# Softmax bases read an item ahead, a second bank for the turn in the second graph layer, and the tail's weights in another order

**Profile.** One profiled execution on the slowest core, in us unless ns is written; L12 is line 12 of the kernel. 1 busy time (PEld: TensorE's weight loads), 2 busy tenths in 40 slices (PEclk: granted clock), 3 DMA queues, 4 the chain that ended last, 5 costly groups with the idle time before them and its releaser, 6 DMA issues. The chain is left out here.

```text
span 3927.6 us, 78659 instructions
## 1 busy us (share of the span) xinstructions
PE 3716.2 (95%) x20989; PEld 3132.5 (80%) x20989; DVE 2506.0 (64%) x7794; ACT 2058.8 (52%) x5159; POOL 968.9 (25%) x1354
## 2 busy tenths in 40 slices
PE   4899999999979999999999899999996999999997
PEld 2799999999869999999999766666664777777775
DVE  9777766666455555555555488888884566666665
ACT  5566666666444444444444466666663434434442
POOL 2233331000022222222222233333332122222221
PEclk9999999999979999999999999999997999999998
DMA  2444333333222222222222244444444323233321
GB/s 72 135 156 140 129 135 140 132 136 134 95 92 84 85 87 85 85 87 87 86 87 87 77 125 133 133 135 134 135 134 119 97 86 107 89 103 96 96 85 36
DMA packets 236783, 419.87 MB, mean 107 GB/s; under 512 B 34619, under 2 KB 116667, under 8 KB 236747
## 3 DMA queue, kind: packets, MB, share of 16 engines
q1 hardware_dynamic: 188986, 291.82, 23.4%
q10 hardware_dynamic: 25936, 86.13, 5.5%
q0 software_dynamic: 21824, 41.50, 3.7%
HBM read 254.25 MB, written 188.37 MB: 113 GB/s over the span
## 5 line engine op out<-in xcount | busy, mean ns | idle before, releaser
L1351 PE MATMUL ps_h<-w_high,features_t_parts 128*128 128x346 f32 (+2 forms) x5120 | 1500.2, 351 | 18.6 <-DVE features_t_parts L1214 18.6
L1351 PEld LDWEIGHTS ps_h<-w_high,features_t_parts 128*128 128x128 f32 x5120 | 920.5, 188 | 121.4 <-issue 81.0
L1351 PE MATMUL ps_h<-w_low,features_t_parts 128*128 128x346 f32 (+2 forms) x2560 | 868.9, 339 | 0.0
L1124 ACT ACTIVATE features_t<-ps_t,bias_c 128x128 f32<-128x128 f32 x1296 | 370.6, 369 | 294.0 <-PE ps_t L1345 284.6
L1351 PEld LDWEIGHTS ps_h<-w_low,features_t_parts 128*128 128x128 f32 x2560 | 484.9, 189 | 10.8
L813 PE MATMUL ps_h<-w,x_norm_t 128*128 128x346 f32 x2844 | 467.7, 322 | 1.6 <-DVE x_norm_t L703 1.6
L813 PEld LDWEIGHTS ps_h<-w,x_norm_t 128*128 128x128 f32 x2844 | 459.3, 190 | 8.4 <-issue 1.9
L1066 POOL TENSOR_TENSOR features_t_parts<-features_t,features_t_parts 128x512 fp32r<-128x512 f32 x160 | 204.5, 1278 | 1007.0 <-ACT features_t_parts L1131 1007.0
L1110 ACT ACTIVATE weights_steep<-ps_b,exponent_shifts 128x64 f32<-128x64 f32 x656 | 215.3, 328 | 410.1 <-DVE exponents L1234 410.1
L1221 DVE TENSOR_REDUCE edge_max<-ps_b 128x4 f32<-128x256 f32 x164 | 69.7, 425 | 349.4 <-PE ps_b L1321 349.4
L1259 DVE SCALAR_TENSOR_TENSOR state<-state,base_scale,ps_a 128x256 f32<-128x256 f32 x648 | 267.3, 474 | 8.9 <-PE ps_a L1337 3.6
(11 more groups left out here) (352 smaller groups left out, 6219.9 us busy)
## 6 DMA issues: line engine op xcount, KB each, us to landing
state<-h_table SPq DMA_DIRECT2D x166, 520.0 KB, 3.6
h_table<-next_rows SPq DMA_DIRECT2D x80, 520.0 KB, 2.7
h_table<-h_rows ACTq DMA_DIRECT2D x79, 520.0 KB
g_xn_t<-x_norm_t_parts SPq DMA_DIRECT2D x80, 512.0 KB, 6.2
x_norm_t_parts<-x_norm_t ACTq DMA_DIRECT2D x79, 512.0 KB, 3.5
x_sum_rows<-x_sums SPq DMA_DIRECT2D x82, 256.0 KB
gnn_out<-next_rows SPq DMA_DIRECT2D x80, 256.0 KB, 2.0
x_sums<-stage SPq DMA_DIRECT2D x79, 256.0 KB, 3.0
```

The lines of the kernel that those rows point to most:

```text
L1124: last = e.activation(ff[:, j, b * P:(b + 1) * P], pst[:, b * P:(b + 1) * P], ACT.Relu, bias=bcol[:, 4 * j + b:4 * j + b + 1])
L1351: last = e.matmul(out, ft[:, p, a, k * P:(k + 1) * P], (wh, wl)[b][:, k, c0:c1], start=(k == 0 and n == 0), stop=(k == KH - 1 and n == 2))
```

**Starting point.**

| what | value |
|---|---|
| time, median of 3 | 3927.76 us (3927.38 to 3928.06) |
| the profiled execution's own time | 3929.19 us |
| its span | 3927.6 us |
| TensorE busy | 3716.2 us, 95% |
| VectorE busy | 2506.0 us, 64% |
| ScalarE busy | 2058.8 us, 52% |
| GpSimd busy | 968.9 us, 25% |
| TensorE busy in 1000 to 1800 us (first graph layer) | 767.6 of 800 us |
| TensorE busy in 2300 to 2700 us (second graph layer) | 389.1 of 400 us |
| TensorE busy in 2950 to 3000 us, and its granted clock | 33.0 of 50 us, 0.80 |
| TensorE busy in 3000 to 3100 us, and its granted clock | 74.8 of 100 us, 0.84 |

**Computes.**

```python
def gat_conv(x, src, dst, W, a_src, a_dst, bias):
    h = (x @ W).reshape(n, H, C)
    al_s = jnp.einsum('nhc,hc->nh', h, a_src)
    al_d = jnp.einsum('nhc,hc->nh', h, a_dst)
    e = jax.nn.leaky_relu(al_s[src] + al_d[dst], NEG_SLOPE)
    emax = jax.ops.segment_max(e, dst, num_segments=n)
    w = jnp.exp(e - emax[dst])
    denom = jax.ops.segment_sum(w, dst, num_segments=n)
    alpha = w / denom[dst]
    out = jax.ops.segment_sum(h[src] * alpha[:, :, None], dst, num_segments=n)
    return out.reshape(n, H * C) + bias
...
    h = jax.nn.relu(gat_conv(x, src, dst, W1, a_src1, a_dst1, b1))
    h = jax.nn.relu(gat_conv(h, src, dst, W2, a_src2, a_dst2, b2))
    return h @ Wfc + bfc
...
    kv = jnp.einsum('bhnd,bhne->bhde', k, v)
    out = jnp.einsum('bhnd,bhde->bhne', q, kv)
    out = out / (normalizer[..., None] + EPS_NORM)
    out = out @ out_w.T + out_b
...
    xn = _layernorm(x, axis=-1)
    x = x + gnn(xn) + mix(xn)
    x = x + experts(_layernorm(x, axis=-1))
```

**Patch.** In the graph layers VectorE reads the base of item i + 3 between the combine and the weights of item i + 2, where it read that of item i + 2 at the item's start; two bases instead of one are carried over the loop's back edge. In the second layer the second half of a turn goes to a bank of its own (ps_h2, which that layer did not use), and both halves are turned one after the other, ahead of products 5, 6 and 7. In the tail's weights the head mask is made first, the masked k-v product and its turn come ahead of the turns of out_w, ScalarE makes the high parts of the experts' weights, and VectorE takes the mix products before the experts' weights; the first group's turned rows are loaded at the end of that block's weight loads and no longer in the next block, in a buffer that now lives over both.

```diff
@@ -972,6 +972,8 @@
              "first_ready second_ready h0_done h1_done h2_done h0_taken h1_taken h2_taken den_ready index_ready n_ready neg_ready node_ready b_dve ended pool_apart pe_apart w_whole w_hi w_lo b_in coming_in").split()
     S = {n: sem(n) for n in names}
     last_done = S["h2_done" if first else "h0_done"]
+
+    turned_in = (pst, pst if first else psh2)
     gathered, loaded, h_out = ([sem(f"{n}{p}_") for p in range(2)] for n in ("gathered", "loaded", "rows_out"))
     tab, res = table.ap(), result.ap()
     half_rows = tab.rearrange("n (a b) -> (n a) b", a=2)
@@ -1121,7 +1123,7 @@
             e.wait_ge(S["turned"], n + 1)
             e.wait_ge(S[("first_ready", "second_ready")[j]], i + 1)
             for b in range(4):
-                last = e.activation(ff[:, j, b * P:(b + 1) * P], pst[:, b * P:(b + 1) * P], ACT.Relu,
+                last = e.activation(ff[:, j, b * P:(b + 1) * P], turned_in[j][:, b * P:(b + 1) * P], ACT.Relu,
                                     bias=bcol[:, 4 * j + b:4 * j + b + 1])
             last.then_inc(S["f_ready"], 1)
 
@@ -1267,7 +1269,7 @@
 
         weights_low(0, 1)
         prepare(0, 0, 0)
-        base = [base_of(e, i) for i in range(2)]
+        base = [base_of(e, i) for i in range(3)]
         softmax_exponents(0, 0, 0, base[0])
         weights_low(2, 3)
         softmax_weights(0, 0, base[0])
@@ -1280,27 +1282,30 @@
         weights_low(6, 7)
         start = c.n - before
 
-        carried = e.alloc_register(f"carried_base{layer}")
-        e.reg_mov(carried, base[1])
+        carried = [e.alloc_register(f"carried_base{layer}_{k}") for k in range(2)]
+        for k in range(2):
+            e.reg_mov(carried[k], base[1 + k])
         n = pairs(e)
         with e.Fori(0, n) as tt:
             it = e.snap(tt)
             c.base, c.n = e.snap(it * start + (start + before)), 0
             for p in range(2):
                 i = e.snap(it * 2 + p)
-                base = [base[1] if p else e.snap(carried, min_val=0, max_val=3 * ROW), base_of(e, i + 2)]
+                base = base[1:] if p else [e.snap(r, min_val=0, max_val=3 * ROW) for r in carried]
                 first_low(i, p)
                 prepare(i + 2, it + 1, p)
                 if not first:
                     summed(i, it, 1 - p)
                 softmax_exponents(i + 2, it + 1, p, base[1])
                 combine(i + 1, 1 - p, base[0])
+                base.append(base_of(e, i + 3))
                 softmax_weights(i + 2, p, base[1])
                 if first:
                     t = tile_of(e, i)
                     e.wait_ge(h_out[p], it * 16 + 16)
                     e.tensor_copy(ho[:, p, DEN:ROW], K["den0"][:, bass.ds(t, 1)].to_broadcast([P, HEADS])).then_inc(S["den_ready"], 1)
-            e.reg_mov(carried, base[1])
+            for k in range(2):
+                e.reg_mov(carried[k], base[1 + k])
             assert c.n == start, (c.n, start)
         if not first:
             summed(e.snap(n * 2), n, 1)
@@ -1339,10 +1344,11 @@
 
         def turn(i, p, j):
             e.wait_ge(S["combined"], i + 2)
-            e.wait_ge(S["f_ready"], i * 2 + j + 1)
+
+            e.wait_ge(S["f_ready"], i * 2 + j + 1 if first or (isinstance(i, int) and i == 0) else i * 2 + j)
             for b in range(4):
                 k = 4 * j + b
-                last = e.transpose(pst[:, b * P:(b + 1) * P], state[:, 2 + p, chunk_at(k):chunk_at(k) + P], K["ident"][:, :])
+                last = e.transpose(turned_in[j][:, b * P:(b + 1) * P], state[:, 2 + p, chunk_at(k):chunk_at(k) + P], K["ident"][:, :])
             last.then_inc(S["turned"], 1)
 
         def product(out, p, ks, c0, c1):
@@ -1393,9 +1399,8 @@
                 else:
                     product(h0[:, :], p, (4,), 0, D)
                     turn(i + 1, 1 - p, 0)
-                    product(h0[:, :], p, (5, 6), 0, D)
                     turn(i + 1, 1 - p, 1)
-                    product(h0[:, :], p, (7,), 0, D).then_inc(S["h0_done"], 1)
+                    product(h0[:, :], p, (5, 6, 7), 0, D).then_inc(S["h0_done"], 1)
 
 
 
@@ -1413,13 +1418,25 @@
                  b2=sb("expert_b2", [GROWS, D], f32r), ks=sb("ksum_by_head", [P, KD, 32]),
                  br=sb("router_b_rep", [P, GT, NE]), b1=sb("expert_b1_c", [P, 2]), sel=sb("expert_rows", [GROWS, 2 * P], f32r),
                  head=sb("head_rows", [P, D], f32r), part=sb("low_rows", [P, 1]),
-                 tri=sb("earlier_b", [P, P], bf16), one=sb("ones_bf", [P, P], bf16), i8=sb("iota_8", [P, NE]))
+                 tri=sb("earlier_b", [P, P], bf16), one=sb("ones_bf", [P, P], bf16), i8=sb("iota_8", [P, NE]),
+                 xt=sb("g_xn_t", [P, 2, KD, GT * P], f32r))
+        sem = semaphores(nc, st)
+
+        T["turned_in"] = sem("t_turned_in")
         with ExitStack() as prep:
-            tail_weights(nc, K, prep, T, out_w, Wr, br, fW1, fb1, fW2, fb2)
-        tail_groups(nc, K, st, T, wq, out, dram)
-
-
-def tail_weights(nc, K, st, T, out_w, Wr, br, fW1, fb1, fW2, fb2):
+            tail_weights(nc, K, prep, T, out_w, Wr, br, fW1, fb1, fW2, fb2, dram)
+        tail_groups(nc, K, st, sem, T, wq, out, dram)
+
+
+def load_turned(e, T, dram, g, last):
+
+    for j in range(GT):
+        row = (NT - 1) * P if last and j >= NT - (NG - 1) * GT else g * GT * P + j * P
+        e.dma_start(T["xt"][:, :, :, j * P:(j + 1) * P].bitcast(f32),
+                    dram["xtt"].ap()[bass.ds(row, P), :].rearrange("p (a k n) -> p a k n", a=2, k=KD)).then_inc(T["turned_in"], 16)
+
+
+def tail_weights(nc, K, st, T, out_w, Wr, br, fW1, fb1, fW2, fb2, dram):
     def sb(name, shape, dt=f32):
         return st.enter_context(nc.sbuf_tensor(name, shape, dt))
 
...
@@ -1453,6 +1470,7 @@
         e.dma_start(wrs[:, :, :], Wr.rearrange("(k p) e -> p k e", p=P)).then_inc(rest_in, 16)
         for r in (0, 32, 64):
             e.dma_start(b2s[r:r + NE, :], fb2).then_inc(rest_in, 16)
+        load_turned(e, T, dram, 0, False)
         e.wait_ge(rest_in, 144)
 
     @block.scalar
@@ -1460,17 +1478,23 @@
         e.dma_start(brs[:, :], br.rearrange("(o c) -> o c", o=1).to_broadcast([P, NE])).then_inc(act_in, 16)
         e.dma_start(T["b1"][:, :], fb1.rearrange("e f -> (e f)").rearrange("(k p) -> p k", p=P), allow_slow_non_contiguous=True)\
          .then_inc(act_in, 16)
+        e.wait_ge(turned, 1)
+        e.activation(kvt[:, :, :], pst[0][:, :].rearrange("p (k d) -> p k d", k=KD), ACT.Copy).then_inc(taken, 1)
         for k in range(KD):
-            e.wait_ge(turned, k + 1)
-            e.activation(owt[:, k, :], pst[k % 2][:, :], ACT.Copy).then_inc(taken, 1)
-        e.wait_ge(turned, KD + 1)
-        e.activation(kvt[:, :, :], pst[0][:, :].rearrange("p (k d) -> p k d", k=KD), ACT.Copy).then_inc(taken, 1)
+            e.wait_ge(turned, k + 2)
+            e.activation(owt[:, k, :], pst[(k + 1) % 2][:, :], ACT.Copy).then_inc(taken, 1)
+        e.wait_ge(rest_in, 144)
+        e.activation(T["w1"][:, 0, :, :], w1s[:, :, :], ACT.Copy).then_inc(w_hi, 1)
+        e.activation(T["w2"][:, 0, :, :], w2s[:, :, :], ACT.Copy).then_inc(w_hi, 1)
         e.wait_ge(act_in, 32)
 
     @block.gpsimd
     def _(e):
         c = Chain(e, pool)
-        c.mark(e.memset(bm[:, :], 0.0))
+        c.link(e.memset(bm[:, :], 0.0))
+        c.link(e.memset(bm[0:64, 0:64], 1.0))
+        e.memset(bm[64:P, 64:P], 1.0).then_inc(head_mask, 1)
+        e.wait_ge(head_mask, 1)
         c.mark(e.memset(sels[:, :], 0.0))
         c.mark(e.memset(heads[:, :], 0.0))
         c.mark(e.memset(lows[:, :], 0.0))
...
@@ -1500,20 +1520,19 @@
 
     @block.tensor
     def _(e):
-        e.wait_ge(ow_in, 16)
-        for k in range(KD):
-            if k >= 2:
-                e.wait_ge(taken, k - 1)
-            for j in range(4):
-                last = e.transpose(pst[k % 2][:, j * P:(j + 1) * P], ow[:, j, k * P:(k + 1) * P], K["ident"][:, :])
-            last.then_inc(turned, 1)
         e.wait_ge(kv_masked, 1)
-        e.wait_ge(taken, KD)
         for k in range(KD):
             last = e.transpose(pst[0][:, k * P:(k + 1) * P], kvm[:, k, :], K["ident"][:, :])
         last.then_inc(turned, 1)
-        e.wait_ge(taken, KD + 1)
+        e.wait_ge(ow_in, 16)
         for k in range(KD):
+            if k:
+                e.wait_ge(taken, k)
+            for j in range(4):
+                last = e.transpose(pst[(k + 1) % 2][:, j * P:(j + 1) * P], ow[:, j, k * P:(k + 1) * P], K["ident"][:, :])
+            last.then_inc(turned, 1)
+        for k in range(KD):
+            e.wait_ge(taken, k + 2)
             if k >= 2:
                 e.wait_ge(p_taken, k - 1)
             e.matmul(psm[k % 2][:, :], kvt[:, k, :], owt[:, k, :], start=True, stop=True).then_inc(products, 1)
@@ -1521,48 +1540,49 @@
     @block.vector
     def _(e):
         c = Chain(e, dv)
-        e.wait_ge(mask, 1)
+        e.wait_ge(head_mask, 1)
+        e.tensor_tensor(kvm[:, :, :], K["kv"][:, :, 0:P], bm[:, :].unsqueeze(1).to_broadcast([P, KD, P]), ALU.mult)\
```

(56 more changed lines are left out.)

**Effect.** Run time went down by 1.0%.

The changed kernel took 3889.24 us (median of 4, 3884.96 to 3890.62) where the kernel before took 3927.91 us in the same comparison; the ratio is 0.9898, 95% interval 0.9881 to 0.9915. That is 38.7 us less. The profiled execution took 3890.62 us with a span of 3889.0 us.

A forecast was written before the change was run, and what follows sets the result against it. The prediction took the second layer's items to be bound mainly by the chain from turn over ScalarE and GpSimd to combine, little by TensorE's waits: 3927.8 - 16 (second layer) - 12 (tail) = 3900 us, 8 in 10 between 3888 and 3913.

The forecast's parts named there:

- The first layer would stay: First graph layer: it has no such TensorE wait for VectorE's first low half, so its time should not change.
- The base read costs TensorE 0.48 us in every pair of items: Second layer, loop's back edge: TensorE waits 0.48 us per pair for VectorE; moving the base load should end most of it.
- Little of TensorE's waits is the item's bound: Second layer: ending the waits gains only about 0.3 us a pair at the back edge, 0.08 us an item for turns.
- The base's term: Second layer, back edge: reading the base later gains about 0.3 us in each of 40 pairs.
- The two parts add up: Second layer: the gains of base and turns were summed, 40 x 0.3 + 80 x 0.08 = 18 us, rounded to 16.
- other waits: Second layer: what other waits take back, for which 18 us was rounded down to 16 us.
- The tail, 12 us: Between second layer and tail's first query: earlier loads and shorter VectorE weight work start the query near 3005.5, 12 us sooner.
- the change of blocks: Tail, between VectorE's last weight and the first query: the block's change was set at about 1 us.
- The other side, 3938 us: Both layers: moved base load delays the alphas, 160 items lose 0.15 us or more, outweighing the tail; slower had chance 0.02.

**Why the prediction was off by 11 us, and where it was right.**

The change made the kernel 38.7 us faster, from 3927.91 to 3889.24 us. The forecast was 28 us, 3900 us, with 8 chances in 10 for 3888 to 3913 us, so the measured time is just inside that range. The main cause of the measured gain is the second graph layer, whose items went from 8.85 us on average (9.11 and 8.59 us in turn) to 8.47 us, 29.1 us in the trace. Two things had held them: TensorE's wait of 0.48 us for VectorE at the loop's back edge, and a chain from one turn over ScalarE, GpSimd and VectorE to the next, which is now 0.2 us shorter. In kernels with the tail's change in all of them (3917.20 us with neither of the layer's parts), reading the base after the combine gave 14.8 us, the turns 7.3 us, and both 28.0 us, where 16 us were forecast for both. The tail gave 10.8 us where 12 us were forecast.

**The first layer would stay.** It did: the second layer's first matmul starts at 2248.83 us, 2248.68 before.

**The base read costs TensorE 0.48 us in every pair of items.** Right, with its cause. With the read put back alone the kernel took 3909.92 us and TensorE waited 19.0 us in 35 times for VectorE's first low half; with the read an item ahead but still at the item's start it took 3908.64 us. It is its place on VectorE, ahead of the first low half at the loop's back edge.

**Little of TensorE's waits is the item's bound: 0.3 us a pair for the base, 0.08 us an item for the turns.** This is the step that failed, by its sizes, above all that of the turns. The chain was right: turn, ScalarE, GpSimd's subtraction, VectorE's operation that waits for it, combine, next turn. With GpSimd's subtraction left out, the kernel with the base ahead and the turns as before fell from 3902.42 to 3888.94 us and its item from 8.65 to 8.47 us. What was mis-sized is what the turns do to that chain. The forecast took 0.09 us at most, the gap between ScalarE's high part and the second half, and set 0.08 us an item, 6 us in all. The rows show 0.22 us: the subtraction starts 4.47 us after the first turn, where it starts 4.69 us after it with the base ahead alone. Most of that comes from ScalarE, where the second half starts 0.54 us after the high part and no longer 0.72 us: two operations that need not wait for each other overlap. With the base ahead, the turns were worth 13.2 us (3902.42 to 3889.24). Of these the second bank gave 3.0 us (3899.41 us with two banks and the turn in its old place) and the turns side by side 10.2 us. The base's term, 12 us, was small too. The forecast took the 0.3 us by which the combine follows the subtraction later in the back-edge item; another 0.16 us lay between the combine's end and the next turn (0.30 us there, 0.14 us with the base ahead). The base alone shortened the pair from 17.70 to 17.30 us and gave 14.8 us.

**The two parts add up.** They do not, and the forecast, which added 12 and 6 us and then took 2 us off for other waits, had the sign of the correction the wrong way round. At the back edge the item was held by TensorE's wait, 9.11 us, and the chain stood 0.46 us behind at 8.65 us. The base alone brings it down to the chain; the other item went from 8.59 to 8.65 us, for a reason that the runs do not show. The turns alone shorten the chain, of which the back-edge item sees little while TensorE waits: with them alone it took 9.07 us in place of 9.11, and the other item 8.47 in place of 8.59. Only with both is every item at 8.47 us, TensorE's own pace. That this is the floor is shown by the changed kernel without the subtraction: 3889.97 us, no faster. TensorE's busy time did not show it: with the base ahead alone, at 8.65 us an item, TensorE counts as busy in all of the 600.00 us from 2300 to 2900 us too.

**The tail, 12 us.** Nearly: with the tail's change alone the kernel took 3917.20 us, 10.8 us less. In the changed kernel's trace VectorE's string of weights takes 10.8 us in place of 14.8 and begins 0.6 us later, so it ends 3.4 us sooner after the last product (28.7 in place of 32.1 us; forecast 3.1), and the wait for the loads is gone. The term that was too small is the change of blocks: about 1 us was set, and it is 3.0 us from the last weight to the first query, 1.9 us without work on VectorE and then three fills of 0.9 us in all on which the query waits. The load's 7 us had hidden them, but the trace before showed them. The split of the 10.8 us between the new order and the early load was read from the trace and not run apart.

**The other side, 3938 us.** The fear was that the base read in its new place holds the chain to the alphas by 0.15 us or more in each of 160 items. It did not: VectorE still waits 0.3 us there for ScalarE's exponentials in each item, and the first layer ends where it did. (160 times 0.15 us against the tail's 12 us would give 3940 us rather than 3938.)

**What to carry to other kernels.**

Where a stage's items alternate between two durations, each has its own bound: price a change for each kind of item and against the next bound behind. Where two parts lift different bounds, both together can give more than the sum of each alone, here 28.0 us against 14.8 and 7.3. When a chain of engines sets the pace, follow it over all its links with the times between starts; a bank or an order that spares one engine its wait can move the links behind it, as it did GpSimd's here. And a scalar that is read into a register is best read where its engine has slack, behind the work that others wait for, and not at the head of a loop.

**What the runs showed of the hardware.**

A VectorE operation on four numbers per partition took 0.17 us alone and 0.75 us when it started within GpSimd's subtraction of 1.28 us, and it ended with it; a maximum of two SBUF inputs did the same as a copy (0.74 us). In the kernel with that maximum, VectorE's reduction from PSUM, started at 2612.55 beside the subtraction of 2612.57, kept its 0.42 us. With the subtraction gone the operation fell to 0.17 us. Within GpSimd's TENSOR_SCALAR of 0.69 us an operation of the same size with two SBUF inputs took 0.16 us, so by the recorded spans not every GpSimd instruction holds VectorE up.

A single read of a number into a register on VectorE, at the head of a loop, made its next operation start 0.6 us after its input was ready (2614.94 against 2614.33), where the same read after the combine cost nothing that the timeline shows.

ScalarE's second half of the features started 0.54 us after its operation on the high part, which lasts 0.63 us, when the turn was long done, and 0.67 to 0.72 us after it when the turn had only just ended or had still to be made.
